# Fifteen block experts loaded into TensorE's registers by one instruction

**Profiler page.** How to read it: one execution, slowest core, us unless ns; L and a number is a source line. 1 busy time by engine, 2 the same in 40 slices (tenths; PEclk the granted TensorE clock), 3 DMA queues, 4 the chain that set the end, 5 groups by cost and what they waited for, 6 DMA issues and landing times.

```text
span 358.5 us, 6000 instructions
## 1 busy us (share of the span) xinstructions
PE 309.1 (86%) x2009; PEld 158.1 (44%) x2009; DVE 252.0 (70%) x694; ACT 183.1 (51%) x370; POOL 166.6 (46%) x189
## 2 busy tenths in 40 slices
PE   0988899867999999999879999999999997559992
PEld 0333444444444434546844444433335264217871
DVE  5997979785577787536578999566667675804873
ACT  3264865943866666450169532554451621008990
POOL 4732954790977788875100100632232500830665
PEclk9999999955899999999998999999999996869998
DMA  7930000310000000300000000012123000143010
GB/s 233 302 77 0 0 3 0 117 74 2 1 2 2 0 3 0 107 14 3 1 0 2 1 2 1 2 59 64 59 68 112 0 2 0 60 125 97 25 37 3
DMA packets 12686, 14.89 MB, mean 42 GB/s; under 512 B 2912, under 2 KB 9067, under 8 KB 12528
## 3 DMA queue, kind: packets, MB, share of 16 engines
q1 hardware_dynamic: 11792, 12.92, 11.8%
q0 software_dynamic: 864, 1.58, 1.3%
HBM read 12.82 MB, written 4.01 MB: 47 GB/s over the span
## 4 chain that ended last, share of the span: by engine, by line
PE 38%; DVE 9%; issue 8%; ACT 8%; POOL 5%; POOLq 0%; ACTq 0%; DVEq 0%
PE ps L1736 6%; PE ps L644 5%; ACT stage L1590 5%; POOL el L560 4%; PE ps L462 4%; PE ps L682 2%; PE ps L656 2%; PE ps L677 2%; DVE qT L772 2%; PE ps L687 2%; PE ps L665 2%; PE ps L631 2%; PE ps L1771 1%; PE ps L455 1%; PE ps L452 1%
## 5 line engine op out<-in xcount | busy, mean ns | idle before, releaser
L560 POOL TENSOR_TENSOR el<-e,eh 128x512 f16<-128x512 f32 x40 | 45.5, 1157 | 22.1 <-ACT eh L550 21.2
L547 ACT ACTIVATE e<-ps 128x512 f32<-128x512 f32 x40 | 24.8, 620 | 30.0 <-PE ps L405 14.9
L772 DVE TENSOR_REDUCE qT<-ps 128x2 f32<-128x308 f32 x64 | 26.9, 469 | 17.6 <-PE ps L644 17.6
L1421 POOL TENSOR_TENSOR big<-stage,big 128x512 f16<-128x512 f32 x16 | 18.4, 1170 | 39.3 <-ACT big L1561 39.3
L572 DVE TENSOR_REDUCE mx<-ps 128x2 f16<-128x308 f32 x64 | 27.9, 480 | 9.0 <-PE ps L391 8.4
L644 PE MATMUL ps<-kT,big 64*128 64x308 f32 x128 | 27.8, 467 | 1.1 <-DVE qT L772 0.8
L1439 POOL DMA_INDIRECT out<-work,ids_i x15 | 16.2, 1081 | 22.7 <-DVE work L1288 16.1
L1608 PE MATMUL ps<-stage,ctxT 128*128 128x512 f32 x48 | 24.7, 662 | 1.4 <-DVE work L1088 1.2
L1736 PE MATMUL ps<-big,work 128*128 128x512 f16 x96 | 22.8, 394 | 2.7 <-DVE work L1135 2.7
L550 ACT ACTIVATE eh<-ps 128x512 f16<-128x512 f32 x40 | 25.0, 624 | 0.0
L405 PE MATMUL ps<-qT,kT 128*128 128x512 f16 x64 | 20.6, 412 | 4.2 <-ACT eh L550 4.2
(11 more groups left out here) (276 smaller groups left out, 733.7 us busy)
## 6 DMA issues: line engine op xcount, KB each, us to landing
stage<-w_in SPq DMA_DIRECT2D x16, 256.0 KB, 2.8
sorted_tokens<-unused_in SPq DMA_DIRECT2D x1, 1927.5 KB, 13.5
stage<-wdown_in SPq DMA_DIRECT2D x1, 1024.0 KB, 4.8
work<-sorted_tokens SPq DMA_DIRECT2D x3, 258.0 KB, 4.7
stage<-wk_in SPq DMA_DIRECT2D x1, 512.0 KB, 3.4
pay<-x_in SPq DMA_DIRECT2D x1, 512.0 KB, 7.5
stage<-wv_in SPq DMA_DIRECT2D x1, 512.0 KB, 8.3
stage<-wq_in SPq DMA_DIRECT2D x1, 512.0 KB, 8.7
```

The costliest lines, as they stand in the source:

```text
L547: act.activation(e32[:, slot, :], ps[:, s_bank(i), :], ACT.Exp).then_inc(s_e, 1)
L560: pool.tensor_tensor(el[:, g % 2, slot, :], e32[:, slot, :], eh[:, g % 2, slot, :], ALU.subtract).then_inc(s_el, 1)
L772: dve.tensor_reduce(mx1[:, g % 2, t, 2 * u:2 * u + 2], ps[:, max_bank(TB * g + t, u), 0:2 * M].rearrange("p (j m) -> p j m", j=2), AX.X, A ...
```

**Timings so far.**

| What | Value |
|---|---|
| Time, median of 3 runs | 361.26 us (360.51 to 363.81) |
| The profiled execution: own time | 360.36 us |
| The profiled execution: span | 358.5 us |
| TensorE matmul busy | 309.1 us (86%) |
| VectorE busy | 252.0 us (70%) |
| ScalarE busy | 183.1 us (51%) |
| GpSimd busy | 166.6 us (46%) |
| Mean granted TensorE clock | 0.939 |

**Reference program.**

```python
def _L1_ffn_ref(x, Wr, br, W1, b1, W2, b2):
    route_logits = jnp.einsum('bsd,de->bse', x, Wr) + br
    selected_expert = jnp.argmax(jax.nn.softmax(route_logits, axis=-1), axis=-1)
    out = jnp.zeros_like(x)
    for e in range(num_experts):
        h = jax.nn.gelu(jnp.einsum('bsd,dh->bsh', x, W1[e]) + b1[e], approximate=False)
        y = jnp.einsum('bsh,hd->bsd', h, W2[e]) + b2[e]
        out = jnp.where((selected_expert == e)[..., None], y, out)
    return out
...
x = x + jnp.tanh(g_ffn[1]) * _L1_ffn_ref(_layernorm(x, axis=-1), ...)
```

**Patch.** The list of fifteen `value_load` calls, one for each block, becomes one call that loads the fifteen adjacent values of `bexp_i` into TensorE's registers, with the same bounds. Its second result is the list of values; the code that uses them is the same.

```diff
             pe.wait_ge(s_tl, 2)
             picked(0)
             pe.wait_ge(s_be, 1)
-            expert = [pe.value_load(bexp_i[0:1, b:b + 1], min_val=0, max_val=E1 - 1) for b in range(NB)]
+            _, expert = nc.values_load_multi_w_load_instructions(bexp_i[0:1, 0:NB], engines=[pe.engine], min_val=0, max_val=E1 - 1)
```

**Predicted.** TensorE, idle 8.15 us in fifteen register loads, was the bound; one load of about 2 us brings the second gather 6.1 us earlier, and with the read-back's caps the gain is about 5.8 us: 361.26 - 5.8 = 355.5 us, range 354.2 to 358.6.

**Outcome.**

| What | Before | After |
|---|---|---|
| Median, 20 runs each | 360.81 us (359.11 to 363.81) | 356.71 us (355.26 to 360.80) |
| Profiled execution: own time, span | 360.36 us, 358.5 us | 356.57 us, 354.8 us |

What follows compares the result with a forecast made beforehand.

Steps and rivals of the forecast that it cites:

- The bound: TensorE between the halves of the gather: idle 8.15 us in its program's fifteen register loads, on the path to the end.
- the checks: Bounds checks of each loaded value in TensorE's program: named only as possibly staying, with no time of their own.
- the sum: TensorE's gap: 8.15 us as fifteen loads of 0.54 us, one 2 us load left, 6.1 us earlier, gain about 5.8 us.
- the one wide load: TensorE's single load with fifteen destinations: between 0.54 and 8.15 us, estimated at 2 us.
- strongest way to no gain: TensorE's load still fetches fifteen values one by one, each checked: 8.15 us stay, about 361.3 us; within 1% had 0.16.
- the likeliest case: TensorE's wide load takes 2 us, second gather and first GELU come 6.1 us earlier; faster by over 1% had 0.80.
- The cap: Read-back of scattered rows from HBM does not move: transposes gain 5.5 us, ScalarE's limit 6.4 us, VectorE's copy 5.9 us.
- the lead: Second half of the gather and first GELU starting about 6.1 us earlier, to survive the read-back.

**Why the prediction held in its direction and missed in size.**

**The bound was right.** TensorE's program, idle between the two halves of the gather, was named as the bound, and the saving passes to the end almost whole: the idle stretch went from 8.15 to 4.07 us, 4.08 us less, and the last scatter came 3.92 us sooner behind the computation of the places. That is the main cause of the measured gain (360.81 to 356.71 us, ratio 0.990): in TensorE's program fifteen loads of one value, 0.30 us each at the median, became one load of fifteen values that takes 1.96 us.

**The step that failed is the checks, to which the sum gave nothing.** The prediction took the idle 8.15 us for fifteen loads of 0.54 us each, and reckoned that only the one wide load would stay, estimated at 2 us. The size of that load was right, 1.96 us. But what stays idle is something else: the wide load starts at 307.9 and is over before the first half of the gather ends at 310.09, and the 4.07 us behind it are thirty check instructions, two for each value, which run from 309.9 to 314.1. So the idle stretch fell by 4.08 us where 6.1 was forecast, and the gain was 4.1 us by the medians, 3.6 us by the ratio, and not 5.8. With the checks left out and all fifteen loads kept, the wait was 3.91 us and the kernel took 356.11 us against 359.72 us for the kernel before beside it, about the gain of the change; with one load and no checks the wait vanished. The prediction had named the checks, in its strongest way to no gain, but gave them no share in the likeliest case. The measured time still lies in its range, 354.2 to 358.6 us, because the range reaches that far up; a gain of over 1%, to which it gave 0.80, is not settled by a measured 0.8% to 1.2%.

**The wait on the chain was not the whole cost.** The experts are ready before the first half of the gather ends, and the loads start at once, beneath it. From the end of the copy that makes the experts ready to the start of the second half:

| | 30 checks | no checks |
|---|---|---|
| fifteen loads | 318.02 - 307.62 = 10.40 us | 313.60 - 307.32 = 6.28 us |
| one load | 314.17 - 307.83 = 6.34 us | at most 312.83 - 309.71 = 3.12 us |

Going from fifteen loads to one takes 4.06 us off, leaving out the checks 4.12 us. If the two add up, 10.40 - 4.06 - 4.12 = 2.2 us are left for one load without checks, and the rows of the load itself agree: 1.96 us in both kernels that have it. The last cell is only a bound, since there the second half waits for the first and not for the load. A load and the checks of its value thus cost about 10.40 / 15 = 0.69 us together, more than the 0.54 us that the idle time alone gives.

The Trainium skill, "Runtime: NRT & Kernel Launch", section "Instruction fetch mechanics", gives about 200 ns a register for a `TENSOR_LOAD`, even in bulk; for fifteen registers that is an estimate of 3.0 us. The load measured here took 1.96 us, 0.13 us a register, with its values in SBUF; for this load the measurement decides.

**The cap was sought in the right place, but mis-sized, and it did not bind.** The prediction expected the read-back from HBM to limit the lead to about 5.5 to 6.4 us. The measured lead of 3.9 us stayed below that, and no wait for the read-back shows. The kernel with one load and no checks reached the read-back: TensorE's transposes waited 1.50 us for it. They started 325.03 - 306.45 = 18.58 us behind the places, where the kernel before has 329.99 - 304.36 = 25.63 us: 7.05 us earlier, not 5.5, as the rows landed 3.75 us after the queue began (at 321.65 + 3.33 = 324.98, from 321.23) and not 5.3. ScalarE then waited 2.07 us for TensorE, an estimated 1.2 of it because TensorE's granted clock stood at 0.50 there (3.49 us from the transposes to the end of the next hidden layer), where the changed kernel has 1.00 (2.27 us). The last scatter came 50.78 - 44.63 = 6.15 us earlier than in the kernel before; that this lies within 5.5 to 6.4 us is in part luck, as neither the earlier landing nor the clock was in the forecast. The kernel's median is 353.30 us against 359.72 us.

**What to carry to other kernels.**

The register loads of this kernel, whose values were given bounds, brought check instructions with them, which no busy time shows: look at the rows of the load's own line in the profile, and price each kind of instruction before dividing a gap by the number of loads. Here the checks, on values that are already clamped, cost as much as the change saved; one load without checks gained 6.4 us (359.72 to 353.30) where the change gained 4.1 (360.81 to 356.71). Before counting on a larger lead, look for the next thing that does not move with it, here the scatter and read-back through HBM.

**What the runs showed of the hardware.**

The bounds check of one register value was two instructions of TensorE's program, 146 and 18 ns long at the median, and with the steps between them it took 0.28 us a value (4.2 us for fifteen). A load of one value from SBUF took 0.30 us at the median, a load of fifteen adjacent values 1.96 us, and in the kernel with one load and no checks that load, from 309.7 on, ran wholly beneath the matmuls that stand before it in the program (307.03 to 313.21).

The granted clock moved as well. In the kernel with one load and no checks the second half of the gather followed the first without a gap and ran in 3.62 us at a granted clock of 1.00; where 4.07 us of idle time lay between, it took 5.31 us and its first part ran at 0.58, mostly the lower of the two levels (1.2 GHz). In the windows view, first half and then second, the kernel after (stretch, busy us of PE, PEld, DVE, ACT, POOL with counts, granted clock, DMA share, GB/s):

```profile
305.10:310.10 5.00, 4.94 (x16) 1.83 (x16) 4.90 (x21) 0.00 (x0) 4.39 (x3) 0.72 0.16 54
314.10:318.20 4.10, 4.03 (x11) 1.49 (x12) 0.00 (x0) 0.00 (x0) 2.70 (x3) 0.58 0.35 122
```

The kernel with one load and no checks:

```profile
307.00:313.10 6.10, 6.07 (x17) 2.30 (x18) 5.96 (x25) 0.00 (x0) 5.37 (x3) 0.57 0.12 45
312.80:316.60 3.80, 3.80 (x20) 1.76 (x19) 1.84 (x5) 0.60 (x1) 2.89 (x4) 1.00 0.29 104
```

The 5.31 - 3.62 = 1.69 us of the second half are not all won: the first half of that execution took 6.18 us at 0.57, against 4.94 us at 0.72. Both halves together took 9.80 against 10.25 us, 0.45 us less besides the gap itself, from one execution of each. The Trainium skill, "TensorE: Matmul & The Clock Gate", section "What's actually happening", has the array throttled by default and released by activity. These stretches agree with it: the 0.58 came behind 4.07 us without work, the 1.00 behind 6.18 us of matmuls.
